# Second attention of a fused transformer kernel: keys projected once, a column of ones for the softmax sums, outputs turned and projected later

**Profile.** The page is one execution under the profiler, slowest core; times in us unless marked ns, Lnnn a source line. Parts: engine busy times, 40 slices in busy tenths (PEclk is TensorE's granted clock), DMA queues, the critical chain, the costliest instruction groups (busy, mean ns, idle before and its releaser), DMA issues. The chain is left out here.

```text
span 2539.3 us, 35552 instructions
## 1 busy us (share of the span) xinstructions
PE 2204.4 (87%) x12142; PEld 1853.9 (73%) x12142; DVE 1572.0 (62%) x3166; ACT 1174.5 (46%) x3576; POOL 325.3 (13%) x398
## 2 busy tenths in 40 slices
PE   4999999999699989997799999999999598177742
PEld 4888888888588867886688889888888477156621
DVE  5666666666533354666546556466467688984489
ACT  4655556655422226774245345354444326543333
POOL 1222222222100000000001011011100120010000
PEclk8999999999799998997899999999999799588976
DMA  4100111000011100000101001010000300002000
GB/s 150 42 18 27 42 43 42 19 24 1 25 50 50 50 17 21 13 4 26 59 26 34 18 26 34 18 42 17 30 4 1 116 21 1 0 1 96 6 1 33
DMA packets 25567, 79.39 MB, mean 31 GB/s; under 512 B 3392, under 2 KB 9280, under 8 KB 20032
## 3 DMA queue, kind: packets, MB, share of 16 engines
q1 hardware_dynamic: 25408, 77.31, 8.8%
HBM read 75.20 MB, written 2.10 MB: 30 GB/s over the span
## 5 line engine op out<-in xcount | busy, mean ns | idle before, releaser
L57 PE MATMUL banks<-m_nT_hi,a_w_q_hi 128*128 128x256 f32 x512 | 149.5, 292 | 5.1 <-DVE a_w_q_lo L1722 4.9
L59 PE MATMUL banks<-m_nT_hi,a_w_q_lo 128*128 128x256 f32 x512 | 144.3, 282 | 0.0
L58 PE MATMUL banks<-m_nT_lo,a_w_q_hi 128*128 128x256 f32 x512 | 144.0, 281 | 0.0
L1615 ACT ACTIVATE a_pT_hi<-banks 128x1024 fp32r<-128x1024 f32 x64 | 65.8, 1028 | 142.9 <-PE banks L1486 142.9
L516 ACT ACTIVATE a_probs<-a_probs,a_neg_max 128x128 f32<-128x128 f32 x256 | 99.8, 391 | 55.5 <-DVE a_neg_max L620 55.5
L1587 ACT ACTIVATE a_probs<-banks,a_neg_max 128x256 f32<-128x256 f32 x256 | 117.5, 478 | 9.7 <-DVE a_neg_max L1675 9.4
L1707 DVE TENSOR_TENSOR a_pT_lo<-banks,a_pT_hi 128x1024 fp32r<-128x1024 f32 x64 | 78.3, 1224 | 69.0 <-ACT a_pT_hi L1615 69.0
L57 PE MATMUL banks<-a_w_o_hi,a_oT_hi 128*128 128x512 f32 x288 | 115.8, 402 | 3.5 <-DVE a_oT_lo L637 1.9
L57 PE MATMUL banks<-a_w_q_hi,m_nT_hi 128*128 128x512 f32 x256 | 108.5, 424 | 10.9 <-DVE a_w_q_lo L580 9.4
L59 PE MATMUL banks<-a_w_o_hi,a_oT_lo 128*128 128x512 f32 x288 | 115.7, 402 | 0.0
L58 PE MATMUL banks<-a_w_o_lo,a_oT_hi 128*128 128x512 f32 x288 | 115.5, 401 | 0.0
(11 more groups left out here) (451 smaller groups left out, 7047.1 us busy)
## 6 DMA issues: line engine op xcount, KB each, us to landing
a_raw_q<-in_L_xattn_Wq SPq DMA_DIRECT2D x16, 1024.0 KB, 4.8
a_raw_o<-in_L_xattn_Wo SPq DMA_DIRECT2D x16, 1024.0 KB, 4.9
f_raw_gu<-in_L_ffn_Wgu SPq DMA_DIRECT2D x7, 1024.0 KB, 5.0
a_raw_kv<-in_L_xattn_Wkv SPq DMA_DIRECT2D x12, 512.0 KB, 5.6
f_weights<-in_L_ffn_gate_up SPq DMA_DIRECT2D x22, 256.0 KB, 5.7
f_raw_d<-in_L_ffn_Wd SPq DMA_DIRECT2D x7, 512.0 KB, 3.7
f_weights<-in_L_ffn_down SPq DMA_DIRECT2D x11, 256.0 KB, 3.2
m_x<-in_x SPq DMA_DIRECT2D x1, 2048.0 KB, 8.5
```

The lines of the kernel that those rows point to most:

```text
L57: pe.matmul(out, sh, mh, start=first, stop=False)
L58: pe.matmul(out, sh, ml, start=False, stop=False)
L59: return pe.matmul(out, sl, mh, start=False, stop=last)
L1615: act.activation(pT[0][:], PT, ACT.Copy).then_inc(s.pT_hi, 1)
```

**Timings so far.**

- median of 3 runs: 2539.04 us (2536.99 to 2541.54)
- the profiled execution: 2541.11 us
- its span: 2539.3 us
- its mean granted TensorE clock: 0.929
- busy share: TensorE, weight loads, VectorE, ScalarE, GpSimd: 87%, 73%, 62%, 46%, 13%

**Reference program.**

```python
q = (query @ Wq).reshape(b, sq, NUM_HEADS, HEAD_DIM).transpose(0, 2, 1, 3)
k = (key @ Wk).reshape(b, sk, NUM_KV_HEADS, HEAD_DIM).transpose(0, 2, 1, 3)
v = (value @ Wv).reshape(b, sk, NUM_KV_HEADS, HEAD_DIM).transpose(0, 2, 1, 3)
k = jnp.repeat(k, rep, axis=1)
v = jnp.repeat(v, rep, axis=1)
scores = jnp.einsum('bhqd,bhkd->bhqk', q, k) * scale
probs = jax.nn.softmax(scores, axis=-1)
out = jnp.einsum('bhqk,bhkd->bhqd', probs, v)
out = out.transpose(0, 2, 1, 3).reshape(b, sq, DIM)
return out @ Wo
...
x = x + _L1_xattn_ref(_layernorm(x, axis=-1), ctx_4096, ctx_4096, L1_xattn_Wq, L1_xattn_Wk, L1_xattn_Wv, L1_xattn_Wo)
```

**Change tried.** Chunk c now holds, of each of the 8 key heads, the c-th of its four query heads. So all chunks use the same keys and values. The keys are projected once, in two pieces, from columns of the weights that are picked out in small strided operations, and stay in place for all chunks. All query, key and output weights are loaded once ahead of the stage, the output rows by one transfer for each of eight heads. Each head's values have a 17th column of ones, so the product of the values also gives the sum of the exponentials, and the accumulator is gone. The output of step b is normalized at the start of step b+1 on VectorE, turned at the end of step b+1 and projected in step b+2. ScalarE copies the turned probabilities ahead of all eight exponentials, and the splits of the first query and key weights go from GpSimd to VectorE.

```diff
...
-        raw_qk = S.sb("raw_qk", [P, KC, 2, P])
-        raw_o = S.sb("raw_o", [P, D])
+        raw_qk = S.sb("raw_qk", [P, CHUNKS, KC, 2, P])
...
-        def load_qk(sp, c):
-            sp.dma_start(raw_qk[:], A["L1_xattn_Wqk"][bass.ds(c, 1)].rearrange("g p c w n -> (g p) c w n")
-                         ).then_inc(s.qk_loaded, 16)
-
-        def load_o(sp, c):
-            sp.dma_start(raw_o[:], A["L1_xattn_Wo"][bass.ds(c, 1)].rearrange("g p n -> (g p) n")).then_inc(s.o_loaded, 16)
...
         def prefetch(sp):
             sp.dma_start(raw_v[:], A["L1_xattn_Wv"]).then_inc(s.v_loaded, 16)
-            load_qk(sp, 0)
+            sp.dma_start(raw_qk[:], A["L1_xattn_Wqk"].rearrange("g p c w n -> p g c w n")).then_inc(s.qk_loaded, 16)
             sp.dma_start(head_mask[:], A["head_mask"]).then_inc(s.mask_loaded, 16)
-            load_o(sp, 0)
+            rows = A["L1_xattn_Wo"].rearrange("g p n -> (g p) n").rearrange("(g j d) n -> g d j n", j=CHUNKS, d=HD)
+            for g in range(HEADS):
+                sp.dma_start(raw_o[g * HD:(g + 1) * HD], rows[g]).then_inc(s.o_loaded, 16)
...
-        w_qk = S.pair("w_qk", [P, KC, 2, P])
+        w_q = S.pair("w_q", [P, KC, P])
+        w_k = S.pair("w_k", [P, KC, P])
         w_o = S.pair("w_o", [P, D])
-        v = S.sb("v", [P, NB, P])
+        v = S.sb("v", [P, NB, HEADS, HD + 1])
...
-        O_TURNED = O[:, 2 * P:3 * P]
+        O_TURNED = K_BANK[:, 0:P]
+        O_HEADS = O[:, 0:HEADS * (HD + 1)].rearrange("p (h d) -> p h d", d=HD + 1)
...
         def run(engine, step):
 
             with engine.Fori(0, LAST) as c:
-                for b in range(1, NB + 1):
+                for b in range(2, NB + 2):
                     step(c, b)
-            for b in range(1, NB):
+            for b in range(2, NB):
                 step(LAST, b)
...
             t, k = b % NB, b // NB
             if t in (1, 2):
-                return 0, 2 * k + 1, t - 1
-            if t == 0:
-                return 1, 2 * k + 1, 1
-            if c is LAST:
-                return None
-            return {3: (1, 2 * k + 2, 0), 4: (1, 2 * k + 2, 1), 5: (0, 2 * k + 2, 0), 6: (0, 2 * k + 2, 1),
-                    7: (1, 2 * k + 3, 0)}[t]
-
-        def k_masks_of(c, b):
-
-            t, k = b % NB, b // NB
-            if t in (0, 1):
-                return 2 * k + 1, ((0, 1), (2, 3))[t]
-            if t in (4, 5) and c is not LAST:
-                return 2 * k + 2, ((0, 1), (2, 3))[t - 4]
-            return None, ()
...
-        @block.sync
-        def _(sp):
-            with sp.Fori(1, CHUNKS) as c:
-
-                sp.wait_ge(s.wk_split, primed(c, 1, 0))
-                sp.wait_ge(s.wq_split, primed(c, 1, 0))
-                load_qk(sp, c)
-                sp.wait_ge(s.o_split, primed(c, 1, 0))
-                load_o(sp, c)
+                return 2 * k + 1, t - 1
+            if t in (5, 6) and c is not LAST:
+                return 2 * k + 2, t - 5
+            return None
+
+        def group_columns(w, chunk, kind):
+
+            from_group = raw_qk[:, chunk, :, kind, :].rearrange("p k (i r) -> p k i r", i=2)
+            to_group = w[:, :, 2 * HD * chunk:2 * HD * (chunk + 1)].rearrange("p k (i d) -> p k i d", i=2)
+            return to_group, from_group
+
+        def q_columns(w, chunk, c):
+
+            to_group, from_group = group_columns(w, chunk, 0)
+            return to_group, from_group[:, :, :, bass.ds(HD * c, HD)]
+
+        def k_columns(w, chunk):
+
+            to_group, from_group = group_columns(w, chunk, 1)
+            return to_group, from_group[:, :, :, 0:HD]
...
         def _(pe):
-            def project(c, w, piece, halves):
-
-                made, read, weights = ((s.q_made, s.q_split, s.wq_split), (s.k_made, s.k_copied, s.wk_split))[w]
+            def project_k(piece):
+                pe.wait_ge(s.wk_split, CHUNKS)
+                pe.wait_ge(s.k_copied, piece)
+                for k in range(KC):
+                    last = mm3(pe, K_BANK, part(w_k, slice(None), k),
+                               part(M.cT, slice(None), k, slice(piece * HALF, (piece + 1) * HALF)), k == 0, k == KC - 1)
+                last.then_inc(s.k_made, 1)
...
+            def project_q(c, piece, halves):
                 tokens = slice(piece % 2 * HALF, (piece % 2 + 1) * HALF)
                 if 0 in halves:
-                    pe.wait_ge(weights, primed(c, 1, piece // 2 + 1))
-                    pe.wait_ge(read, primed(c, 2, piece))
+                    pe.wait_ge(s.wq_split, primed(c, CHUNKS, CHUNKS * (piece // 2 + 1)))
+                    pe.wait_ge(s.q_split, primed(c, 2, piece))
                 for half in halves:
                     for k in (2 * half, 2 * half + 1):
-                        last = mm3(pe, (Q_BANK, K_BANK)[w], part(w_qk, slice(None), k, w),
-                                   part((M.nT, M.cT)[w], slice(None), k, tokens), k == 0, k == KC - 1)
+                        last = mm3(pe, Q_BANK, part(w_q, slice(None), k), part(M.nT, slice(None), k, tokens),
+                                   k == 0, k == KC - 1)
                 if 1 in halves:
-                    last.then_inc(made, 1)
+                    last.then_inc(s.q_made, 1)
...
             def weigh_v(c, b):
-                pe.wait_ge(s.oT_split, primed(c, NB, b))
+                if b:
+                    pe.wait_ge(s.o_normed, nth(c, NB, b))
                 for h in range(HEADS):
                     if h % QUAD == 0:
                         pe.wait_ge(pT_copied[h // QUAD], primed(c, NB, b + 1))
 
-                    first = (c + b // NB) * (2 * HD) + (h // QUAD) * HD
-                    last = pe.matmul(O[:, h * HD:(h + 1) * HD], pT[:, h], v[:, b % NB, bass.ds(first, HD)],
-                                     start=True, stop=True)
+                    last = pe.matmul(O_HEADS[:, h], pT[:, h], v[:, b % NB, h], start=True, stop=True)
                 last.then_inc(s.o_made, 1)
...
-            def step(c, b, first=False):
+            def step(c, b):
                 if steps_on(c, b):
                     score(c, b + 1)
-                if not first:
+                turn_p(c, b)
+                if b and piece_of(c, b):
+                    piece, half = piece_of(c, b)
+                    project_q(c, piece, (half,))
+                if b >= 2:
+                    project_out(c, b - 2)
+                weigh_v(c, b)
+                if b:
                     turn_o(c, b - 1)
-                turn_p(c, b)
-                if not first and piece_of(c, b):
-                    w, piece, half = piece_of(c, b)
-                    project(c, w, piece, (half,))
-                if not first:
-                    project_out(c, b - 1)
-                weigh_v(c, b)
...
-            project(0, 1, 0, (0, 1))
-            project(0, 0, 0, (0, 1))
+            project_k(0)
...
-            project(0, 1, 1, (0, 1))
+            project_k(1)
             score(0, 0)
             pe.wait_ge(s.v_copied, 2)
-            step(0, 0, first=True)
+            pe.wait_ge(s.ones_made, 1)
+            step(0, 0)
+            pe.wait_ge(s.k_copied, 2)
+            step(0, 1)
             run(pe, step)
+            project_out(LAST, NB - 2)
             turn_o(LAST, NB - 1)
             project_out(LAST, NB - 1)
...
-            def hi_w(c, w, chunk):
-
-                act.wait_ge(s.qk_loaded, nth(c, 16, 16 * (chunk + 1)))
-                act.wait_ge((s.q_made, s.k_made)[w], primed(c, 2, 2 * chunk))
-                act.activation(w_qk[0][:, :, w], raw_qk[:, :, w], ACT.Copy).then_inc((s.wq_hi, s.wk_hi)[w], 1)
-
-            def hi_o(c, chunk):
-                act.wait_ge(s.o_loaded, nth(c, 16, 16 * (chunk + 1)))
-                act.wait_ge(s.y_made, primed(c, NB, NB * chunk))
-                act.activation(w_o[0][:], raw_o[:], ACT.Copy).then_inc(s.o_hi, 1)
+            def hi_wk():
+                act.wait_ge(s.qk_loaded, 16)
+                for chunk in range(CHUNKS):
+                    to, of = k_columns(w_k[0], chunk)
+                    act.activation(to, of, ACT.Copy).then_inc(s.wk_hi, 1)
+
+            def hi_wq(c, n):
+
+                act.wait_ge(s.q_made, primed(c, 2, 2 * n))
+                for chunk in range(CHUNKS):
+                    to, of = q_columns(w_q[0], chunk, c + n)
+                    act.activation(to, of, ACT.Copy).then_inc(s.wq_hi, 1)
+
+            def hi_o(c, n):
+                act.wait_ge(s.o_loaded, 16 * HEADS)
+                act.wait_ge(s.y_made, primed(c, NB, NB * n))
+                act.activation(w_o[0][:], raw_o[:, bass.ds(c + n, 1), :].rearrange("p j n -> p (j n)"),
+                               ACT.Copy).then_inc(s.o_hi, 1)
...
-            def hi_k(c, piece, copies):
-                if 0 in copies:
-                    act.wait_ge(s.k_made, primed(c, 2, piece + 1))
-                    act.wait_ge(s.k_split, primed(c, 2 * QUAD, QUAD * piece))
-                    act.activation(k_raw[:], K_BANK, ACT.Copy).then_inc(s.k_copied, 1)
```

(196 more changed lines are left out.)

**Estimate beforehand.** TensorE was taken to set the pace: 17.6 us of matmuls and some 4 us of waits made 21.5 us; after give-backs 17 us, less 3 us for the clock, net about 14 us: 2525 us, range 2503 to 2546 us.

**After the run.** Change in run time: -1.6%.

The changed kernel took 2498.39 us (median of 4 runs, 2496.78 to 2500.29), against 2538.35 us before (now the median of 4 runs): 40 us less, a ratio of 0.9841 (95% interval 0.9829 to 0.9854).

The account below looks back on a forecast made before the run.

Parts of the forecast that it names:

- The key matmuls: In the stage, twelve groups of six projection matmuls leave TensorE at 1.47 us each, about 17.6 us won.
- TensorE never waits in the steady steps.: In steady steps TensorE starts one instruction after another, so other engines' waits for it cost nothing; no separate size.
- The waits in the steps without projection: In the five last steps of before, later projection and shorter exponentials cut two waits totalling 0.78 us; some 4 us won.
- The clock: In 18 of 32 steps, without projection and of short products, more time at the lower level loses 3 us.
- What was to be given back: Step 1's exponentials behind five copies of the second key piece, about 3 us, and small weight splits, about 1 us.
- some 250: The length of the changed stage as the prediction took it, in us.
- the terms 21.5 less 4: In the stage, 21.5 us won, less about 3 and about 1 us given back; the prediction wrote 17 us left.
- The rival: Clock falls to 0.50 in most pairs without projection, costing over 30 us; kernel about 2553 us; chance of slower 0.23.

**Why the prediction named the right side and far too small a gain.**

The 40 us have two main causes of about equal size. TensorE lost 72 key matmuls; put back alone into the changed kernel, they cost 19 us. The other 21 us are waits of TensorE, and falls of its clock that went with them. Most of these waits come from ScalarE, whose key copies and accumulator reads made the next scores late: the kernel before, without the key copies of the later chunks but with all its key matmuls, was 13 us faster, and without the accumulators it was 13 us faster as well. The rest are waits in steps without projection, where the output, turned and projected in the very next step, came late; with that alone put back, the changed kernel was 15 us slower.

**The key matmuls.** The prediction took twelve groups of six matmuls at 1.47 us, 17.6 us. The intervals say 12 times 1.38 us (5.86 less 4.48), 16.6 us, and the kernel with these matmuls put back was 19 us slower than the changed one, one fall of the clock included. This step held.

**"TensorE never waits in the steady steps."** This step failed. An average seems to bear it out (TensorE busy 24.76 of 25 us), but there short waits vanish, and a score that starts late still counts as busy. In the kernel before, every fourth interval between two turns of an output was 7.0 us instead of 5.82, and the next at least 6.08, or more where the clock fell, because ScalarE copied keys for 1.9 and then 1.3 us ahead of the second half of the exponentials. Six such pairs in the loop are 6 times 1.19 and 6 times 0.26 us, 8.7 us, without the clock (the 0.26 us are seen in three of the six; in the other three the clock had fallen). With the key copies left out all intervals of the first three chunks were 5.8 us. The prediction counted the key copies of chunks 1 to 3 nowhere: it priced what the change removes from TensorE, and not what it removes from the engine that TensorE waits for.

**The waits in the steps without projection.** The prediction put two waits of 0.78 us together against the later projection and the shorter exponentials, and won them in five last steps only, 4 us. The step fell from 5.72 to 4.47 us, 1.25 us and not 0.78. The profile shows a wait only where it leaves a gap behind the modelled end of a matmul, and by the starts more was lost: from the scores to the projection of the output it was 2.54 us before and 1.74 after, from there to the values 1.32 and 0.79, and from the values to the next scores 1.86 and 1.94. Such a step took 5.72 us before, 5.36 us there without accumulators, 5.14 us in the changed kernel with the output one step later only, and 4.47 us in the changed kernel; so the later output is worth 0.66 us of it, and the accumulators about 0.36. The larger point is that 18 of the 32 steps are now such steps. With turning and projection put back to one step later, the kernel was 15 us slower; with the accumulators put back it was 25 us slower. So neither is a small extra: without either, most of the time won with the key matmuls would have gone into waits.

**The clock.** The prediction had 3 us lost to more time at 1.2 GHz, reasoning that steps of short products draw the clock down. It went the other way. Before, the clock fell to 1.2 GHz for over 3 us three times inside the stage (near 1033, 1060 and 1111 us), 4.9 us by the intervals, and then from 1159 to 1173 us and from 1176 us to the end. After, from 985 to 1141 us it was at 2.4 GHz throughout, through all pairs of steps without projection, and the stretch from the scores of step 27 to the last addition took 27.3 us instead of 36.8. In these traces a fall inside the stage comes, as a rule, behind a step in which TensorE waited or its halves ran one after the other, but such a step does not always bring one. Before, the clock fell behind three of six scores whose second half had waited 0.24 us; with the accumulators put back into the changed kernel, it fell within 1.5 us of five of seven waits for split queries of 0.31 to 0.48 us; the changed kernel itself waited 0.25 us for split queries at 1117 us, and the clock stayed. That the waits cause the falls is thus not shown, only that both went together: without the key copies there was none up to 1140 us. The Trainium skill, "TensorE: Matmul & The Clock Gate", section "A second HAM failure mode: psum-queue depth-cycling", describes another kernel, in which TensorE idles for short moments between groups of matmuls often enough that the clock swings between its two levels. The traces of this case agree in part, with waits of 0.2 to 0.7 us ahead of falls of more than 3 us.

**What was to be given back.** The prediction had 3 us for the five key copies ahead of the exponentials of step 1 and 1 us for small weight splits. TensorE did wait 0.60 us in step 1, but from the first scores to those of step 2 it took 19.97 us after and 20.10 us before, as the kernel before paid its own waits there, and the first scores came 0.6 us earlier. Nothing was given back.

The sum closes to about a microsecond. Up to the scores of step 27 the stage is 30.1 us shorter: 16.6 of matmuls, 8.7 of stretched steps and 4.9 of clock are 30.2, where smaller differences of up to 0.9 us, such as a wait of 0.81 us for the normalized output in step 2 of the kernel before, are left out and happen to cancel. From there to its end it is 9.5 us shorter, and its first scores are 0.6 us earlier: 40.2 us between the two timelines. Of the 9.5 us, 2.8 were won in steps 27 and 28, nearly all at the full clock; how far the rest are clock and how far waits was not separated. What each part of the change is worth alone is not known either: put back one at a time they cost 19, 15 and 25 us, more than the 40 together, so they overlap. ScalarE's copy of the turned probabilities, now ahead of all exponentials, and the loads of all weights at once were not tried alone.

Two smaller readings were off as well. The stage took 217 us and not some 250, and the terms 21.5 less 4 leave 17.5 us and not 17; neither changes the forecast by more than half a microsecond.

The rival was that the clock would be at 1.2 GHz in most of the new pairs of steps and the kernel end at 2553 us, which lay above the stated range of 2503 to 2546 us. It did not come: every such pair up to 1141 us ran at 2.4 GHz. The changed kernel with accumulators went a part of that way: in steps that wait, it had 0.90 of the clock between 985 and 1146 us instead of 0.99, and took 2522.8 us.

**What to carry to other kernels.**

An average of 99% busy does not say that an engine never waits. List the interval from step to step over the whole stage: a 7.0 among intervals of 5.8 names the step to look at, and the next late start on the engine names what made it late. When a change removes work, price it on every engine that touched it, and for a stage whose steps get shorter, look first at which other engine's chain fits into the new step; here ScalarE's exponentials ended at 1002.12 us, just ahead of the scores that overwrite their inputs at 1002.15 us. Closing short waits can give back more than their length: the key copies stretched steps by 8.7 us, and without them the kernel took 13 us less.

**What the runs showed of the hardware.**

- Two matmuls of 64 rows each, on the two halves of the array's rows, run side by side. Six of them, paired, and the start of the next transposes are 0.89 us apart (1001.34 to 1002.23 us), and 1.54 us where the halves came one after the other (1005.80 to 1007.34 us). So scores that show as `x1` instead of `x2` cost 0.65 us there, without any idle time being shown. The Trainium skill, "TensorE: Matmul & The Clock Gate", section "Part 3: Packing small matmuls — row/col tiling", says that matmuls on separate row groups run at the same time; this trace agrees.
- An accumulator on an exponential of 128x128 lengthens the distance from one start to the next from about 0.25 us (six took 1.67 us and eight 2.17 us, in the changed kernel) to 0.34 us (1003.50 to 1003.84 us, with the accumulators put back).
- Seventeen columns of values for each head cost TensorE no more than sixteen: the sixteen matmuls of a step took 1.85 us at the full clock in the kernel before (1056.16 us) and in the changed one (1128.97 us).
- The granted clock varies between executions of one kernel: without the key copies it took 2511.9 us at a mean granted clock of 0.939 and 2525.7 us at 0.931.
